# Expert stage: page rows loaded four at a time without a check of each, and the result copy moved to VectorE

## The edit

ScalarE loads four page rows with one call and without the check of each value; the minimum with the highest legal row is taken once, where the table is made, and the table is moved to an aligned word. The result copy goes from ScalarE to VectorE, where it stands between the index of tile b + 3 and the gating of tile b + 2, and handles tile b - 1.

```diff
-        r_row = ar.take(EID, parts=1).bitcast(I32)
+        r_row = ar.take((1 - ar.at) % 4 + EID, parts=1).bitcast(I32)[:, -EID:]
...
-            def e_load(it, t):
-                first = act.value_load(r_row[0:1, bass.ds(it * EB + t, 1)], min_val=0, max_val=SLOTS - P)
+            def e_places(it, t, count):
+
+                _, first = nc.values_load_multi_w_load_instructions(
+                    r_row[0:1, bass.ds(it * EB + t, count)], engines=(ACT_ENGINE,), min_val=0, max_val=SLOTS - P,
+                    skip_runtime_bounds_check_because="r_tables keeps every entry between zero and SLOTS - P")
+                return list(first)
+
+            def e_load(t, first):
                 act.dma_start(e_xs[t % EB], d_rows[bass.ds(first, P), :]).then_inc(e_ld[t % EB], 16)
 
+            firsts = e_places(0, 0, 4) + e_places(0, 4, 4) + e_places(0, EB, 3)
             for b in range(EB):
-                e_load(0, b)
-
-            def e_turn(it, t):
+                e_load(b, firsts[b])
+
+            def e_turn(it, t, first):
                 act.wait_ge(e_tp_ok, it * EB + t + 1)
                 nc.scalar.copy(flat(e_xT[t % 2]), psum[:, t % 2, 0:D]).then_inc(e_xT_ok, 1)
                 if in_range(it * EB + t + EB, SLOT_TILES):
 
                     act.wait_ge(e_ix_ok, it * EB + t + 1)
-                    e_load(it, t + EB)
+                    e_load(t + EB, first)
...
-            def e_out(it, t):
-                act.wait_ge(e_dn_ok, it * EB + t + 1)
-                wait_from_one(act, e_st[t % EB], it * 16)
-                nc.scalar.copy(e_o[t % EB], psum[:, 6 + t % 2, 0:D]).then_inc(e_o_ok, 1)
-
             def e_steps(it):
+                firsts = [None] * 4
                 for b in range(EB):
-                    for part, t in ((e_turn, b + 3), (e_gate, b + 2), (e_out, b)):
-                        if in_range(it * EB + t, SLOT_TILES):
-                            part(it, t)
...
+                    if b % 4 == 0 and in_range(it * EB + b + 3 + EB, SLOT_TILES):
+                        firsts = e_places(it, b + 3 + EB, 4)
+                    if in_range(it * EB + b + 3, SLOT_TILES):
+                        e_turn(it, b + 3, firsts[b % 4])
+                    if in_range(it * EB + b + 2, SLOT_TILES):
+                        e_gate(it, b + 2)
...
-                ts(r_rowi, r_page, float(P), None, ALU.mult)
+                ts(r_rowi, r_page, float(P), float(SLOTS - P), ALU.mult, ALU.min)
...
+            def e_out(it, t):
+                dve.wait_ge(e_dn_ok, it * EB + t + 1)
+                wait_from_one(dve, e_st[t % EB], (it + t // EB) * 16)
+                nc.vector.tensor_copy(e_o[t % EB], psum[:, 6 + t % 2, 0:D]).then_inc(e_o_ok, 1)
...
-                    for part, t in ((e_index, b + 3), (e_hidden, b + 2), (e_turned, b + 1)):
+                    for part, t in ((e_index, b + 3), (e_out, b - 1), (e_hidden, b + 2), (e_turned, b + 1)):
...
+            e_out(LAST, EB - 1)
```

More of the change, by code:

```diff
@@ L49 @@
 DROWS = 3
+ACT_ENGINE = mybir.EngineType.Activation
 EPS = 1e-5
@@ L892, in e_gate @@
                 nc.scalar.activation(e_sg[t % 2], psum[:, 2 + t % 2, 0:HID], ACT.Silu).then_inc(e_sg_ok, 1)
-            def e_out(it, t):
-                act.wait_ge(e_dn_ok, it * EB + t + 1)
-                wait_from_one(act, e_st[t % EB], it * 16)
-                nc.scalar.copy(e_o[t % EB], psum[:, 6 + t % 2, 0:D]).then_inc(e_o_ok, 1)
             def e_steps(it):
+                firsts = [None] * 4
                 for b in range(EB):
-                    for part, t in ((e_turn, b + 3), (e_gate, b + 2), (e_out, b)):
-                        if in_range(it * EB + t, SLOT_TILES):
-                            part(it, t)
-            e_turn(0, 0)
-            e_turn(0, 1)
+                    if b % 4 == 0 and in_range(it * EB + b + 3 + EB, SLOT_TILES):
[4 more added lines that the diff above has]
+                        e_gate(it, b + 2)
+            e_turn(0, 0, firsts[EB])
+            e_turn(0, 1, firsts[EB + 1])
             e_gate(0, 0)
-            e_turn(0, 2)
+            e_turn(0, 2, firsts[EB + 2])
             e_gate(0, 1)
```

## The computation

```python
topk_idx, w = _route(xf, router_w, e_bias)
fe = topk_idx.reshape(-1)
order = jnp.argsort(fe, stable=True)
tok = order // K
sorted_x = xf[tok]
group_sizes = jnp.bincount(fe, length=E).astype(jnp.int32)
g = jax.lax.ragged_dot(sorted_x, gate_w, group_sizes)
u = jax.lax.ragged_dot(sorted_x, up_w, group_sizes)
h = jax.nn.silu(g) * u
o = jax.lax.ragged_dot(h, down_w, group_sizes)
o = o * w.reshape(-1)[order][:, None]
routed = jnp.zeros_like(xf).at[tok].add(o)
```

## Where the time went without the edit

| | |
|---|---|
| median of 3 runs | 2426.78 us (2424.46 to 2433.13) |
| profiled execution, its span | 2430.57 us, 2428.8 us |
| busy in the span: PE / DVE / ACT / POOL | 82% / 65% / 51% / 50% |
| down matmul (L1309), first to last start | 1576.6 to 2297.4 us |
| ScalarE: page copy L884, Silu L892, result copy L897, mean | 387, 277, 368 ns |
| VectorE: gating L1802, copy of hidden L1806 (128x128), index L1798, mean | 288, 284, 153 ns |
| VectorE: a lookup L1813, L1818, L1822, mean | 682, 682, 676 ns |
| GpSimd: indirect store L635, mean | 959 ns |

### Its profile

One profiled execution on the slowest core, in us unless ns is written; L12 is line 12 of the kernel. 1 busy time (PEld: TensorE's weight loads), 2 busy tenths in 40 slices (PEclk: granted clock), 3 DMA queues, 4 the chain that ended last, 5 costly groups with the idle time before them and its releaser, 6 DMA issues.

```text
span 2428.8 us, 42113 instructions
## 1 busy us (share of the span) xinstructions
PE 1995.5 (82%) x9016; PEld 1280.5 (53%) x9017; DVE 1573.7 (65%) x3436; ACT 1241.4 (51%) x2454; POOL 1222.9 (50%) x905
## 2 busy tenths in 40 slices
PE   6992989989889898989988799498988889889800
PEld 2330555656555555568776455265555555556500
DVE  5886999989999999757897641133333333332288
ACT  3675877768777777556674323133333333333300
POOL 0002888779788787411476556544444434444400
PEclk9995999999999999989997999699999999999955
DMA  4234331221212212299323322355544465444487
GB/s 149 97 155 188 101 99 49 92 90 51 95 42 96 96 44 96 72 338 339 102 93 115 129 83 94 103 158 149 161 128 146 150 205 153 125 117 125 128 320 280
DMA packets 167591, 324.92 MB, mean 134 GB/s; under 512 B 21666, under 2 KB 112804, under 8 KB 156452
## 3 DMA queue, kind: packets, MB, share of 16 engines
q1 hardware_dynamic: 88260, 168.14, 21.3%
q10 hardware_dynamic: 51552, 78.65, 11.2%
q0 software_dynamic: 27648, 76.58, 8.5%
HBM read 173.61 MB, written 149.69 MB: 133 GB/s over the span
## 4 chain that ended last, share of the span: by engine, by line
PE 31%; DVE 24%; issue 14%; ACTq 12%; ACT 10%; DMA 4%; POOL 2%; DVEq 2%; SPq 0%; POOLq 0%
DVE arena L1478 7%; ACTq L876 6%; PE psum L1052 5%; ACTq L877 5%; PE psum L1019 5%; ACT arena L892 3%; PE psum L1235 3%; DMA arena<-d_outs 2%; PE psum L960 2%; DVE arena L1806 2%; PE psum L963 2%; DVE arena L1495 2%; ACT arena L725 2%; PE psum L1068 2%; ACT psum L752 2%
## 5 line engine op out<-in xcount | busy, mean ns | idle before, releaser
L1478 DVE TENSOR_TENSOR_SCAN arena<-psum,arena 128x512 f32<-128x512 f32 x512 | 622.3, 1267 | 37.3 <-ACT psum L752 30.0
L597 POOL TENSOR_TENSOR arena<-arena 128x2048 f32<-128x2048 f32 x128 | 580.4, 4535 | 0.1
L635 POOL DMA_INDIRECT d_outs<-arena x320 | 306.8, 959 | 434.5 <-DVE arena L1798 332.2
L752 ACT ACTIVATE psum<-arena,a_neg 128x512 f32 (+1 forms) x512 | 350.4, 689 | 126.8 <-DVE arena L1478 123.1
L1802 DVE TENSOR_TENSOR arena<-arena,psum 128x128 f32<-128x128 f32 x320 | 92.2, 288 | 489.6 <-ACT arena L892 489.6
L1052 PE MATMUL psum<-arena,s_ident 128*128 128x512 f32 x768 | 406.2, 612 | 0.0
L1019 PEld LDWEIGHTS psum<-s_ident,arena 128*128 128x128 f32 x2048 | 244.6, 145 | 301.8 <-ACT arena L725 113.9
L1019 PE MATMUL psum<-s_ident,arena 128*128 128x128 f32 x2048 | 313.7, 284 | 70.7 <-ACT arena L725 53.9
L1297 PE MATMUL psum<-arena 128*128 x1280 | 337.1, 386 | 10.2 <-DMA arena<-in_experts 5.6
L892 ACT ACTIVATE arena<-psum 128x128 f32<-128x128 f32 x320 | 88.7, 277 | 455.9 <-issue 379.0
L628 POOL DMA_INDIRECT d_rows<-arena,s_ct x256 | 248.0, 969 | 133.5 <-issue 83.4
(11 more groups left out here) (210 smaller groups left out, 2732.4 us busy)
## 6 DMA issues: line engine op xcount, KB each, us to landing
d_rows<-arena SPq DMA_DIRECT2D x40, 1056.0 KB, 12.2
arena<-d_rows ACTq DMA_DIRECT2D x320, 132.0 KB, 2.2
arena<-d_bc SPq DMA_DIRECT2D x128, 256.0 KB, 3.2
arena<-d_outs ACTq DMA_DIRECT2D x32, 1024.0 KB, 7.2
arena<-in_experts SPq DMA_DIRECT2D x64, 384.0 KB, 3.4
arena<-d_delta SPq DMA_DIRECT2D x9, 1024.0 KB, 4.9
arena<-d_xc SPq DMA_DIRECT2D x9, 1024.0 KB, 8.0
arena<-d_sz SPq DMA_DIRECT2D x9, 1024.0 KB, 6.9
```

The source lines that it names most:

```text
L597: nc.gpsimd.tensor_tensor(c_dbx[:, n % 2, :].rearrange("p (g t) -> p g t", g=DG), c_u[:, c % 2, :].rearrange("p (g t) -> p g t", g=DG), b, ...
L635: pool.indirect_dma_start(d_outs, bass.IndirectOffsetOnAxis(ap=e_idx[b], axis=0), e_o[b], None).then_inc(e_st[b], 16)
L752: nc.scalar.activation(psum[:, DA + g % DA_BANKS, :], c_delta[:, c % 2, g * CHUNK:(g + 1) * CHUNK], ACT.Exp, scale=a_neg[:, g, n:n + 1]).t ...
L1478: nc.vector.tensor_tensor_scan(c_h[:, n % HSLOTS, g, :], psum[:, DA + g % DA_BANKS, :], c_dbx[:, n % 2, g * CHUNK:(g + 1) * CHUNK], c_carr ...
```

## Expected

TensorE was to bound the expert stage: 2.0 us a tile plus 0.45 per eight tiles, 650 to 660 us, saving 61 to 71, with some 3 us from the first row loads: 2354 us, range 2328 to 2374.

## Timing with the edit

The kernel now needs 5.7% less time.

The changed kernel takes 2288.48 us (median, 2284.81 to 2294.24), the kernel before 2425.62 us beside it: a ratio of 0.9431, 95% interval 0.9403 to 0.9459, 137 us less. The profiled execution has a span of 2292.3 us. In it the down matmuls start from 1579.9 to 2162.0 us, 582.1 us for 320 tiles or 1.82 us each; before it was 720.8 us, 2.25 us each. The stage accounts for 138.7 us, the whole difference.

What follows compares the result with a forecast made beforehand.

Steps and rivals of the forecast that it cites:

- the chain of waits: Expert stage, lookup part: waits pass through ScalarE and VectorE, never TensorE; row load and transfer issue hold 41%, Silu 13%, lookups 15%.
- TensorE as the next limit: Expert stage after the change: ScalarE and VectorE work falls behind TensorE's, at 2.03 to 2.06 us a tile.
- less work on ScalarE: Expert stage: most of line 876's 22% of the chain and the 0.37 us result copy leave ScalarE.
- the floor for TensorE: Expert stage: start gaps within a tile sum to 2.06 us, less about 0.06, so at least 2.0 us a tile.
- more hopeful 1.95 us: Expert stage: if TensorE's register work hides better, a tile falls to 1.95 us and the saving rises to 97 us.
- the load line's 22%: Line 876, ScalarE's page-row load in the expert stage: its share of the chain of waits, most of it to go.
- The turn of TensorE's loop: Expert stage: each turn of TensorE's loop costs some 0.45 us more per eight tiles, on top of 2.0 a tile.
- The first eight row loads: The first eight page-row loads become three, worth some 3 us.
- the lookup ahead of an index: Expert stage, VectorE: a weight lookup ahead of the index that ScalarE waits for delays everything.
- the length of VectorE's copy: Result copy moved to VectorE: estimated 0.28 to 0.57 us, VectorE then about 1.3 us a tile, 2.0 with a lookup.
- The slower kernel: VectorE, its copy between index and gating, becomes the chain: 2.35 us a tile, 2459 us; slower by over 0.5%: 0.03.

## Review

### Why the prediction was wrong

The prediction was 2354 us with a range of 2328 to 2374, and the kernel took 2288.48 us. The direction, the chain of waits and TensorE as the next limit were right. The size of the gain was not, 137 us instead of 72, and neither was the source given for it, less work on ScalarE.

**The main cause** of the gain is the place of the load. Before, ScalarE loaded and checked a page row after the wait for VectorE's index, and Silu stood behind it in the same queue; VectorE's gating waited for Silu, and its next index stood behind the gating. That closes a loop of about 2.06 us, 2.65 with a lookup. The changed kernel loads the rows ahead of the waits. Moving the load and check alone, unchanged and with the result copy still on ScalarE, gave 2299.2 us, 0.9461 of the time before. The time from index to issue was 0.93 us with the load after the wait and 0.32 us with it before.

**The step that failed** was the floor for TensorE. The prediction took the four gaps between matmul starts in one tile of the kernel before, from hidden transpose to down, page transposes, gate/up and the next hidden transpose (0.39, 0.54, 0.21, 0.92 us), took off 0.06, and called 2.0 us a tile the limit. But TensorE had been waiting for VectorE in that tile. After the change they were 0.11, 0.43, 0.22 and 0.87 us, 1.63 in sum, and the mean tile, the loop's turn included, took 1.82 us. Over 320 tiles the difference between the forecast 2.03 to 2.06 and 1.82 is 67 to 77 us, which covers the miss of 66 us. The prediction's more hopeful 1.95 us named a fitting reason, that TensorE's register work hides once it waits for nobody, but was still 0.13 us a tile too high.

The waits of the trace showed the sign. Idle time of the down matmul's weight load (us in total, times, longest), before and then after:

```profile
PEld psum L1309 <- issue: 77.8, 308, 0.3
```

```profile
PEld psum L1316 <- issue: 21.5, 90, 0.3
```

Before, 0.25 us a tile was put down to "issue", as if it were TensorE's own. In most tiles it followed a second wait for VectorE, the copy of the hidden rows that the down matmul reads. In the tile that the prediction used, the hidden transpose starts at 2250.81 us and the copy is this one:

```profile
2250.68 0.28 DVE L1806 COPY arena<-psum 128x128 f32<-128x128 f32 x1
```

It ends at 2250.96, and the down matmul's weight load starts at 2251.20, 0.24 us later. Between 1600 and 2290 us no tile has a shorter distance, and 220 of 302 have one under 0.25; after the change, between 1600 and 2150 us, it is 71 of 299. In other tiles the copy was not the last: in the tile whose hidden transpose starts at 2255.39 it had ended at 2255.14, and the gap was still 0.37 us. There TensorE's register instructions between the two matmuls are what is left; no run separates them from the wait. Nor does a run isolate why the second gap shrank by 0.11 us.

In a tile of the changed kernel the down matmul's weight load starts at 1803.85, together with the hidden transpose. The Trainium skill, "TensorE: Matmul & The Clock Gate" (the table of specifications at its head), says that TensorE's queue pulls weight loads ahead of matmuls in flight; that tile agrees, as the transpose, 0.27 us long, is still running when the load starts.

**TensorE's busy share** did not warn either. From 1700 to 1800 us, all engines, before and then after (PE, PEld, DVE, ACT, POOL, then the clock):

```profile
1700.00:1800.00 100.00, 90.16 (x394) 59.51 (x395) 34.25 (x147) 35.74 (x130) 41.61 (x44) 1.00 0.49 147
```

```profile
1700.00:1800.00 100.00, 99.43 (x505) 76.35 (x504) 64.62 (x246) 35.31 (x113) 53.97 (x57) 1.00 0.64 188
```

PE looked 90% busy, yet 505 matmul records instead of 394 went through afterwards, 1.28 times as many, while its busy time grew by 1.10. The weight loads' busy time grew by the same 1.28. The Trainium skill, "Perfetto Trace Analysis", section "Identifying the Most-Contended Engine", says that matmul busy share is not a good measure of how close a kernel is to its limit, and to use the weight loads' busy share and the share of peak arithmetic instead; for the weight loads these two rows agree.

**The result copy** was named among what ScalarE is spared, as part of the gain. It is none of it: moved alone, the kernel took 2432.86 us, 1.0027 of before; put back on ScalarE in the changed kernel, 2281.53 us, 0.9403 of before. In both pairs the kernel with the copy on VectorE was some 7 us the slower one; with each row loaded and checked by itself ahead of the waits there was no clear difference (0.9453 of before with the copy on VectorE, 0.9461 on ScalarE). Before, ScalarE made the copy while VectorE was gating and copying, so it was not on the path. The chain of waits from 1800 to 1809 us in the kernel before had not listed its line, and that was to be believed.

**The removed check and the joint load** were expected to take most of the load line's 22% of the chain of waits off ScalarE. The chain's line was right, its reading as a saving of work was not: with each row loaded and checked by itself, early, the kernel took 2292.55 us, 1.0018 times the changed kernel's 2288.48. They bring something only where ScalarE keeps the result copy: 0.9403 of the time before with the joint, unchecked load, 0.9461 with the old load moved ahead of the waits, some 14 us apart.

**The turn of TensorE's loop** was put at 0.45 us per eight tiles; after the change it is 2.33 + 1.98 - 2 x 1.63 = 1.05 us. That worked against the gain, and without it the miss would have been larger. **The first eight row loads**, joined into three, were to save 3 us; the first down matmul of the profiled runs starts anywhere from 1571.6 to 1582.9 us, so that can't be read.

**What held**: the chain of waits through ScalarE and VectorE, the lookup ahead of an index that delays everything behind it, the length of VectorE's copy (0.42 us, forecast 0.28 to 0.57), and that TensorE is the next limit. The slower kernel, with VectorE as the chain at 2.35 us a tile, did not come about.

### What to carry to other kernels

When two engines' queues wait for each other, draw the loop by the order of each queue, and ask of every instruction in it whether it needs the wait ahead of it; a register load that depends on nothing can be moved above the wait for the price of a register. Here that move alone was worth 131 us of the 137. A floor for an engine is not the sum of its start gaps in a tile in which it waited: take it from a tile in which nothing was late, or call it an upper bound. A gap that the profile calls "issue" can stand right behind a wait: look at when the operand's producer ended.

### What the runs showed of the hardware

A load of four values into registers took little more than one of a single value: the trace has a median of 310 ns for 78 loads, almost all of four, after the change, against 279 ns for one before. The check of one value took 152 ns and the assertion 18 ns more. With ScalarE's 0.6 us of load, check and gaps ahead of a wait, and Silu, two copies and an issue in the same queue, a tile took 1.85 us on average, only 0.03 more than in the changed kernel and 0.05 more than with the joint, unchecked load and the same two copies on ScalarE. The weight load of the down matmul started no sooner than 0.24 us after the end of VectorE's copy that it reads.
